# Two paddings that shift the block buffers of a two-layer graph network by 128 bytes in SBUF

## The chip, the cores and the metric

The kernel runs on one core of one Trainium2 chip. Its time is the device time of one execution in microseconds (us). The profile is of one execution and gives, beside its own time, the span from the first to the last instruction.

## The reference

Two message-passing layers over one graph with 625 nodes of 256 features and 20,625 edges sorted by destination. Cut to what matters:

```
# layer 0, per edge (512 hidden, edge features 256)
e    = relu(edge_attr_256 @ We1 + be1) @ We2 + be2
msg  = relu(x[src] + e)
out  = mlp2((1 + eps) * x + segment_sum(msg, dst), Wn1, bn1, Wn2, bn2)
x    = layernorm(x + out)
# layer 1, per edge (256 hidden, edge features 64)
ei   = concat(x[src], edge_attr_64)
msg  = sigmoid(ei @ Wg + bg) * (relu(ei @ W1 + b1) @ W2 + b2)
x    = layernorm(x + layernorm1(segment_sum(msg, dst) + x) * gamma + beta)
```

## The kernel before

The edges are cut into 41 blocks of 512 (the last is shorter); a block is four tiles of 128 edges. Each engine has its own hand-written instruction stream and waits on semaphores; `run_steps` writes the first blocks out, loops over pairs of blocks, and writes the last out. Block buffers come in two halves, q = 0 and 1, for even and odd blocks.

To keep float32 accuracy, TensorE works on split values: a value v is stored as a rounded part in the type fp32r (suffix h) and the rest (suffix l), and a product takes three passes, h\*h, l\*h and h\*l. In a matmul one operand stands still in the array (a "weight load" ahead of it, 128 x 128), the other is streamed past (the "moving" operand).

**Layer 0, one step of TensorE** (`layer0`, L589): `h_mm` (L569) makes the hidden layer of block b: 24 matmuls with a tile of `we1` standing and 512 columns of `xh` or `xl` moving. `z_mm` (L585) makes the second product of block b-1: 48 matmuls with 128 columns of `hh` or `hl` standing and 256 columns of `we2` moving. `scatter` (L553) sums the messages of block b-2 by destination: 24 bf16 matmuls with parts of `mf`, `rf` and `low` standing and the 32 columns of a `onehot` moving. Meanwhile DMAs bring `raw` (2,048 bytes a row) and, gathered by `src`, rows of `xtab` into `xg`; ScalarE makes `xh` from `raw` (L401), GpSimd `xl` (L346), ScalarE `hh` and `hf` (L430, L433), VectorE `hl` (L873), the message (L882) and its split parts (L890, L896).

**Layer 1, one step of TensorE** (`layer1`, L740): `u_mm` (L722, L723: 128 columns of `xh` standing, 256 of `wp_hi` or `wp` moving, 8 matmuls), `th_mm` (L703: tiles of `xg` standing, `ident` moving, 8 transposes; L705, L707: `wp_hi` or `wp` standing, 512 columns of `xh` moving, 4 matmuls), `c_tile` (L735: `hh`, `hl` standing, 256 columns of `w2` moving, 24 matmuls) and the same scatter. In this layer `xh` holds the 64 split edge features, stored in DRAM by layer 0 as `eparts` and loaded by SyncE (L273). Between the layers stands a stretch on the nodes (L641, L651, L661, L670).

**Where the buffers lie.** SBUF tensors are placed one after another in the order of their `sb(...)` lines, each beginning at the next multiple of 32 bytes in its partition. The first large one, `we1_raw`, begins at 16512. What matters below is the place of a tensor's start modulo 256 bytes. Slices within a buffer step by multiples of 512 bytes, so every slice used in the block loops has the start of its tensor.

| tensors | start mod 256, before | after the change |
|---|---|---|
| `we1`, `we2`, `w2`, `wp_hi`, `wp`, `ident`, `ones_f`, `ones_r`, all raw weights | 128 | 128 |
| `iota` (96512) | 0 | 0 |
| `raw` (99072), `xh` (107264), `xl` (115456), `xg` (123648), `mf_gate` (140032), `rf`, `low`, `onehot` (168704) | 0 | 128 |
| `hh` (169280), `hl`, `hf`, `er`, `ex`, `hT` | 64 | 64 |

`pt` (the per-node products stored to `ptab`) lies in `mf_gate`, and `r1T` (hidden values of the nodes) in `xg`.

Of the kernel before, what the change touches and what calls it, by code (L numbers as in the profile page):

```python
# [32 lines left out]
P = 128  # L33
# [62 lines left out]
def gnn_two_layers(nc, x, xT, src, dst, dst_first, efT, eaT, We1, be1, We2, be2, Wn1, bn1, Wn2, bn2, eps,  # L96
                   W1, b1, W2, b2, Wg, bg, gamma, beta, out):
    with ExitStack() as ctx:
        def sb(name, shape, dt=F32):
            return ctx.enter_context(nc.sbuf_tensor(name, shape, dt))  # L100
# [42 lines left out]
        iota = sb("iota", [P, NWIN * WIN])  # L143


        raw = sb("raw", [P, 2, KD, BLK])
        xh = sb("xh", [P, 2, KD, BLK], F32R)
        xl = sb("xl", [P, 2, KD, BLK], F32R)
# [11 lines left out]
        r1T = xg[:, :, :, :].rearrange("p a t d -> p (a t d)")[:, 0:KH * NODES].rearrange("p (k n) -> p k n", k=KH)  # L160
        pt = mf_gate[0:NP, :, :, :, :].rearrange("p g a t d -> p (g a t d)")[:, 0:NT * 2 * D].rearrange("p (t d) -> p t d", t=NT)
        onehot = sb("onehot", [P, 2, TPB, WIN], BF16)
        sb("apart", [P, 16])
        hh = sb("hh", [P, 2, KH, BLK], F32R)
        hl = sb("hl", [P, 2, KH, BLK], F32R)
        hf = sb("hf", [P, 2, BLK])
# [972 lines left out]
```

## Time and profile before

| | |
|---|---|
| median of 3 runs | 847.84 us (847.27 to 848.01) |
| the profiled execution: its own time | 847.31 us |
| its span | 845.4 us |
| TensorE busy | 95% of the span |
| VectorE busy | 76% of the span |
| mean granted TensorE clock | 0.984 of full speed |

TensorE's busy time is not its pace: matmuls overlap, and one shown as 280 ns can follow the one before it by less than half of that. Their pace is read from the distance between starts, or from the chain of work, whose pieces do not overlap and which names how many matmuls each piece holds.

### The profile page before, as it was taken

The numbers are of one execution on the slowest core, as the hardware profiler recorded it, in microseconds if no ns is written. First come the engines' busy times: TensorE is split into PE (matmuls) and PEld (weight loads), VectorE is DVE, ScalarE is ACT, GpSimd is POOL, SyncE is SP. The second block draws the span as 40 slices with busy tenths as digits, with TensorE's granted clock in tenths as the row PEclk, the third lists the DMA queues.
The fourth block names the chain that finished last, engine by engine and source line by source line (L and its number), as shares of the span: only waits on it lengthen the run. The fifth ranks groups of instructions, "written<-read, shape, count | busy, mean of one in ns | idle before, by whom it ended". The sixth has DMA issues, their size and how long they took to land.

```text
span 845.4 us, 19982 instructions
## 1 busy us (share of the span) xinstructions
PE 804.2 (95%) x6958; PEld 733.4 (87%) x6958; DVE 638.3 (76%) x958; ACT 465.7 (55%) x731; POOL 489.9 (58%) x417
## 2 busy tenths in 40 slices
PE   7899999999999999999999998979999999999981
PEld 5789889988998899889988997779999999999981
DVE  5498777677667776776677664449999999999984
ACT  4376665666566656665666543225555555555531
POOL 3577666566656665666566630166676676666600
PEclk9999999999999999999999999989999999999996
DMA  4874433443344334433443220167776766666710
GB/s 155 263 223 138 137 106 101 134 136 102 104 136 136 106 102 133 136 102 104 136 136 106 73 66 24 61 197 203 215 207 199 215 205 199 205 198 206 214 30 31
DMA packets 63703, 120.11 MB, mean 142 GB/s; under 512 B 9980, under 2 KB 31590, under 8 KB 63671
## 3 DMA queue, kind: packets, MB, share of 16 engines
q0 software_dynamic: 20864, 63.89, 27.3%
q1 hardware_dynamic: 42374, 55.82, 21.4%
q8 instruction: 17, 0.28, 0.1%
q14 instruction: 16, 0.12, 0.0%
q10 hardware_dynamic: 432, 0.00, 0.0%
HBM read 106.50 MB, written 13.18 MB: 142 GB/s over the span
## 4 chain that ended last, share of the span: by engine, by line
PE 85%; DMA 5%; DVE 3%; issue 3%; POOL 1%; SPq 0%; ACT 0%; DVEq 0%; ACTq 0%; POOLq 0%
PE bank L585 26%; PE bank L569 13%; PE u_banks L569 12%; PE bank L735 12%; PE bank L553 6%; PE bank L703 4%; PE u_banks L722 3%; PE bank L705 2%; PE bank L707 2%; PE u_banks L723 2%; DMA xg<-ptab,src_all 1%; DMA be2b<-in_be 1%; POOL xg L337 1%; PE bank L604 1%; DMA xtab<-yn 1%
## 5 line engine op out<-in xcount | busy, mean ns | idle before, releaser
L337 POOL DMA_INDIRECT xg<-ptab,src_all x162 | 171.4, 1058 | 92.8 <-DVE mf_gate L997 42.1
L337 POOL DMA_INDIRECT xg<-xtab,src_all x162 | 170.7, 1054 | 56.5 <-issue 40.3
L585 PE MATMUL bank<-we_h,hh 128*128 128x256 f32 x648 | 181.3, 280 | 0.0
L585 PE MATMUL bank<-we_l,hh 128*128 128x256 f32 x648 | 181.1, 280 | 0.0
L585 PE MATMUL bank<-we_h,hl 128*128 128x256 f32 x648 | 180.8, 279 | 0.0
L346 POOL TENSOR_TENSOR xl<-raw,xh 128x1024 fp32r<-128x1024 f32 (+1 forms) x40 | 94.4, 2361 | 121.0 <-ACT xh L401 121.0
L873 DVE TENSOR_TENSOR hl<-hf,hh 128x512 fp32r<-128x512 f32 (+1 forms) x164 | 116.6, 714 | 60.3 <-ACT hf L433 60.0
L585 PEld LDWEIGHTS bank<-we_h,hh 128*128 128x128 f32 x648 | 121.7, 188 | 2.0 <-issue 0.4
L439 ACT ACTIVATE mf_gate<-mf_gate 128x512 f32<-128x512 f32 x81 | 51.2, 633 | 130.2 <-DVE mf_gate L882 128.4
L585 PEld LDWEIGHTS bank<-we_l,hh 128*128 128x128 f32 x648 | 121.4, 187 | 1.6
L585 PEld LDWEIGHTS bank<-we_h,hl 128*128 128x128 f32 x648 | 121.5, 188 | 0.0
L896 DVE TENSOR_TENSOR low<-rf 128x512 bf16<-128x512 f32 x81 | 106.6, 1316 | 0.1
L882 DVE TENSOR_TENSOR mf_gate<-bank,xg 128x512 f32<-128x512 f32 x81 | 55.9, 691 | 52.5 <-PE bank L585 50.8
L501 ACT ACTIVATE hh<-bank 128x512 fp32r<-128x512 f32 (+1 forms) x82 | 48.6, 593 | 80.2 <-PE bank L707 80.2
L890 DVE TENSOR_TENSOR rf<-mf_gate 128x512 f32<-128x512 f32 x81 | 71.1, 877 | 28.6 <-ACT mf_gate L439 28.6
L735 PE MATMUL bank<-w_h,hh 128*128 128x256 f32 x324 | 90.7, 280 | 0.4 <-ACT bank L510 0.4
L735 PE MATMUL bank<-w_l,hh 128*128 128x256 f32 x324 | 90.8, 280 | 0.0
L735 PE MATMUL bank<-w_h,hl 128*128 128x256 f32 x324 | 90.4, 279 | 0.0
L569 PE MATMUL bank<-xh,we_h 128*128 128x512 f32 (+1 forms) x164 | 68.9, 420 | 9.2 <-issue 3.7
L430 ACT ACTIVATE hh<-bank,be1c 128x512 fp32r<-128x512 f32 (+1 forms) x82 | 56.0, 683 | 37.1 <-PE bank L569 33.2
L510 ACT ACTIVATE bank<-b2b 128x512 f32<-128x512 f32 x81 | 48.7, 602 | 41.5 <-DVE mf_gate L1029 36.8
L569 PE MATMUL bank<-xl,we_h 128*128 128x512 f32 (+1 forms) x164 | 64.9, 396 | 0.0
(133 smaller groups left out, 2071.7 us busy)
## 6 DMA issues: line engine op xcount, KB each, us to landing
raw<-in_efT SPq DMA_DIRECT2D x40, 512.0 KB, 4.1
eparts<-ex SPq DMA_DIRECT2D x80, 128.0 KB
xh<-eparts SPq DMA_DIRECT2D x40, 256.0 KB
er<-in_eaT SPq DMA_DIRECT2D x80, 64.0 KB
xg<-xtab,src_all POOLq DMA_INDIRECT x162
xg<-ptab,src_all POOLq DMA_INDIRECT x162
ptab<-mf_gate SPq DMA_DIRECT2D x5, 250.0 KB
wn<-in_Wn SPq DMA_DIRECT2D x2, 512.0 KB
```

The source lines that it names most:

```text
L337: nc.gpsimd.indirect_dma_start(xg[:, q, t, 0:width], None, table, bass.IndirectOffsetOnAxis(ap=src_all[:, b * TPB + t:b * TPB + t + 1].bit ...
L346: nc.gpsimd.tensor_tensor(xl[:, q, :, 0:e], raw[:, q, :, 0:e], xh[:, q, :, 0:e].bitcast(F32), ALU.subtract).then_inc(L[0]["lo_done"], 1)
L430: nc.scalar.activation(hh[:, q, m, 0:e], bank[m][:, 0:e], ACT.Relu, bias=be1c[:, m:m + 1])
L439: nc.scalar.activation(mf[:, q, tiles, :], mf[:, q, tiles, :], ACT.Relu).then_inc(L[0]["relu_done"], 1)
L553: mm = nc.tensor.matmul(bank[6 + u][:, f * WIN:(f + 1) * WIN], part, onehot[:, u, t, :], start=(t == 0 and n == 0), stop=(t == tiles_of(b) ...
L569: mm = nc.tensor.matmul(bank[m][:, 0:e], we1[w][:, k, m * P:(m + 1) * P], v[:, q, k, 0:e], start=(n == 0), stop=(n == len(passes) - 1))
L585: mm = nc.tensor.matmul(bank[4 + c][:, (t % 2) * D:(t % 2 + 1) * D], v[:, q, k, t * P:(t + 1) * P], we2[w][:, k, :], start=(n == 0), stop= ...
L735: mm = nc.tensor.matmul(bank[4 + c][:, (t % 2) * D:(t % 2 + 1) * D], lhs, rhs, start=False, stop=(n == len(passes) - 1), skip_group_check= ...
L873: nc.vector.tensor_tensor(hl[:, q, m, 0:e], hf[:, m % 2, 0:e], hh[:, q, m, 0:e].bitcast(F32), ALU.subtract).then_inc(L[0]["hl_done"], 1)
L882: nc.vector.tensor_tensor(mf[:, q, 2 * c:2 * c + 2, :], bank[4 + c][:, :].rearrange("p (t d) -> p t d", t=2), xg[:, q, 2 * c:2 * c + 2, 0: ...
L890: nc.vector.tensor_tensor(rf[:, q, tiles, :], m, upper(m), ALU.subtract).then_inc(L[0]["rest_done"], 1)
L896: nc.vector.tensor_tensor(low[:, q, tiles, :], rf[:, q, tiles, :], upper(rf[:, q, tiles, :]), ALU.subtract).then_inc(L[0]["mp2_done"], 1)
```

## The change

Two allocations that nothing reads or writes. `ahead` puts 128 bytes in front of `raw`; `apart`, which stood in front of `hh` with 64 bytes, gets 192. All tensors from `raw` to `onehot` begin 128 bytes later. All from `hh` on begin 256 bytes later, that is at the same place modulo 256. The instructions, their order, their waits and the DMAs are the same on every engine; only addresses differ. The last tensor, `off_i`, ends at about 221,800 bytes of its partition.

```diff
         iota = sb("iota", [P, NWIN * WIN])
 
 
+        sb("ahead", [P, 32])
         raw = sb("raw", [P, 2, KD, BLK])
         xh = sb("xh", [P, 2, KD, BLK], F32R)
         xl = sb("xl", [P, 2, KD, BLK], F32R)
...
         onehot = sb("onehot", [P, 2, TPB, WIN], BF16)
-        sb("apart", [P, 16])
+        sb("apart", [P, 48])
         hh = sb("hh", [P, 2, KH, BLK], F32R)
         hl = sb("hl", [P, 2, KH, BLK], F32R)
```

## Rows read from the trace of the kernel before

**Rows 1.** Who waited for whom, TensorE's waits over the whole span

```profile
engine line waited for: us in total, times, longest us
PE bank L703 <- DMA xg<-ptab,src_all: 5.8, 3, 4.0
PE bank L604 <- issue: 5.4, 2, 2.8
PE bank L569 <- issue: 3.7, 2, 3.6
PE bank L569 <- POOL xl L346: 2.8, 1, 2.8
```

**Rows 2.** Busy time by stretch: the steady part of layer 0 and of layer 1

```profile
core 0: us, PE busy (x) PEld busy (x) DVE busy (x) ACT busy (x) POOL busy (x), PEclk, DMA share, GB/s
120.00:500.00 380.00, 378.30 (x3039) 342.28 (x3036) 270.04 (x382) 237.47 (x380) 241.97 (x189) 1.00 0.41 116
600.00:800.00 200.00, 199.15 (x2122) 189.32 (x2123) 194.48 (x284) 107.77 (x156) 134.09 (x126) 1.00 0.70 205
```

**Rows 3.** Chain of work in layer 0, 60 to 100 us: start us, us, what

```profile
72.32 2.88 PE bank L569 x12
75.20 2.79 PE u_banks L569 x12
77.99 5.65 PE bank L585 x48
83.64 0.61 PE bank L553 x24
```

**Rows 4.** Chain of work in layer 1, 600 to 620 us

```profile
606.65 0.12 PE u_banks L723
...
607.48 0.44 PE bank L703 x4
607.92 0.23 PE bank L705
608.15 0.23 PE bank L707
608.38 0.44 PE bank L703 x4
...
609.28 2.83 PE bank L735 x24
```

**Rows 5.** Timeline of layer 0: start us, us, engine, line, operation

```profile
207.81 0.39 PE L569 MATMUL u_banks<-xh,we_h 128*128 128x512 f32 x1
208.04 0.40 PE L569 MATMUL u_banks<-xl,we_h 128*128 128x512 f32 x1
208.28 0.39 PE L569 MATMUL u_banks<-xh,we_l 128*128 128x512 f32 x1
```

**Rows 6.** Chain of work between the layers and at layer 1's start, 515 to 560 us

```profile
523.95 1.74 PE bank L651 x8
...
535.43 1.72 PE u_banks L670 x4
...
543.50 5.94 DMA ptab<-mf_gate
...
553.48 3.58 DMA xg<-ptab,src_all
```

**Rows 7.** Timeline: four transposes in layer 1, warm-up matmuls near the end

```profile
601.04 0.60 PE L703 MATMUL bank<-ident,xg 128*128 128x128 f32 x4
819.81 2.51 PE L604 MATMUL bank<-ones_f 128*128 128x128 f32 x21
```

**Rows 8.** Groups by line and shape: count, busy us, mean ns of one

```profile
L882 DVE TENSOR_TENSOR mf_gate<-bank,xg 128x512 f32<-128x512 f32 x81 | 55.9, 691 | 52.5 <-PE bank L585 50.8 <-DMA xg<-xtab,src_all 1.6
L792 DVE TENSOR_TENSOR we_l<-we_raw,we_h 128x512 fp32r<-128x512 f32 x2 | 1.3, 683 | 0.0
L401 ACT ACTIVATE xh<-raw 128x1024 fp32r<-128x1024 f32 x40 | 41.8, 1045 | 11.3 <-DMA raw<-in_efT 11.3
L420 ACT ACTIVATE we_h<-we_raw 128x1024 fp32r<-128x1024 f32 x1 | 1.1, 1059 | 0.3 <-DMA we_raw<-in_We 0.3
L1004 DVE TENSOR_TENSOR rf<-mf_gate 128x1024 f32<-128x1024 f32 x40 | 48.8, 1221 | 0.0
L816 DVE TENSOR_TENSOR we_l<-we_raw,we_h 128x1024 fp32r<-128x1024 f32 x1 | 1.2, 1203 | 0.0
```

**Rows 9.** Busy time by stretch: weights loaded at the start; layer 0 under way

```profile
4.00:6.00 2.00, 2.00 (x11) 2.00 (x11) 0.00 (x0) 0.98 (x2) 0.00 (x0) 1.00 1.12 384
36.00:38.00 2.00, 2.00 (x10) 1.64 (x9) 1.84 (x3) 1.37 (x3) 1.54 (x3) 1.00 1.06 397
```

**Rows 10.** Who waited for whom, all engines, 600 to 800 us

```profile
POOL xg L337 <- DVE mf_gate L997: 35.1, 30, 1.8
PE bank L703 <- DMA xg<-ptab,src_all: 0.7, 1, 0.7
```

## The prediction

> **What bounds the kernel now.** I read TensorE's waits first, then the steady stretches, then the chain of work. TensorE waits for hardly anything: the five largest entries are a few us in all, at the starts of the layers [rows 1]. In the steady part of layer 0 it is busy 378.3 of 380 us, in layer 1 199.15 of 200, at the full clock of 2.4 GHz (granted 1.00) in both [rows 2]. The chain of work there is TensorE's own instructions, one behind the other [rows 3, 4]. So the time is the number of matmuls by their distance. VectorE is second: 194.5 of 200 us in layer 1, which leaves it 5.5 us, or 2.75%; in layer 0 it has 110 of 380 us free [rows 2]. Of the others GpSimd comes nearest, with its gathers: in layer 1 it waited 35.1 us out of 200 for VectorE to free `xg`, which is slack of more than 1 us in each step of about 6.4 us [rows 10].
>
> The distances, from pieces of the chain divided by their counts:
>
> - L585, 48 matmuls of 256 columns in 5.65 us: 117.7 ns each [rows 3]. L735, 24 in 2.83: 117.9 [rows 4].
> - L569, 24 matmuls of 512 columns in 2.88 + 2.79 us: 236 ns, of which the first is longer; the second dozen alone gives 232.5 [rows 3].
> - L705 and L707: 230 ns for 512 columns; L723: 120 for 256 (one piece, good to 10 ns; I go on with 118); L703: 110 [rows 4].
>
> At 2.4 GHz 256 columns are 107 ns and 512 are 213. All fp32r matmuls take about 8 to 10% more than that. Plain fp32 matmuls do not: L670 (512 columns) has 4 in 1.72 us, 430 ns each, and L651 (256) 8 in 1.74, 217 ns, which is two streams of 213 and of 107 with 2 or 3 ns over [rows 6]. So there is something in the fp32r stream that costs 18 to 20 ns in 512 columns. Whether that something is touched by where the operands begin is the question of this change.
>
> **The change, part by part.** No instruction, wait or DMA comes or goes. What changes is the distance modulo 256 bytes between the operands that are read at the same time.
>
> *L585 and L735 (hh, hl standing at 64; we2, w2 moving at 128).* Nothing changes: cost 0. They are 1,944 + 972 matmuls at 118 ns, 344 us of the span.
>
> *L569 (we1 standing at 128, xh/xl moving at 0, afterwards both at 128).* 984 matmuls, 40 full blocks of 24 and a short one of 24, about 229 us. The same question holds for L722 and L723 (xh standing, wp moving: distance 128 becomes 0; 324 matmuls), L705 and L707 (164) and L703 (xg against ident, 324). What the trace says on distance: three cases are in it, and their stretch is the same. Distance 64 (L585, L735) gives 117.7 to 117.9 per 256 columns [rows 3, 4]; distance 128 with the moving operand at 0 gives 232.5 per 512, that is 116.3 per 256 [rows 3]; distance 128 with the moving operand at 128 (L723) gives 120 as rounded [rows 4]. The stretch grows with the columns, 11 ns in 256 and 19 in 512, while each matmul has one weight load of the same size. A clash between the weight load and the moving stream would cost the same in both. This speaks for a cause in the moving stream alone, whatever stands; and that stream runs at about the same pace from 0 (L569) and from 128 (L585, L735). I take 0.
>
> Bounds for distance 0, which these loops never have. From above: the warm-up matmuls of `ones_f` with itself, the nearest row with distance 0: 21 in 2.51 us, less the 0.27 of the last, over 20, is 112 ns; the transposes L703, as long and at distance 128, are (0.60 - 0.27) / 3 = 110 [rows 7]. That is 2 ns in 110, 1.8%. On L569 it is 4.2 ns by 984 = 4.1 us; the touched matmuls of a step of layer 1 are 8 of 118, 4 of 230 and 8 of 110 ns, 2.75 us, and 1.8% of that by 41 blocks is 2.1 us. In all +6.2 us. From below: were the whole stretch gone from the touched matmuls, as in L670 (430 for two streams, 215 for one [rows 6]), L569 would gain 17.5 ns by 984 = 17.2 us, L705 and L707 15 by 164 = 2.5, L722 and L723 about 10 by 324 = 3.2: -23 us. The two sides' likelier part is small: L569's starts lie 0.23 and 0.24 us apart in turn [rows 5], so the trace itself shows two levels about 8 ns apart at one and the same address distance; if all came to the lower, the mean falls by some 4 ns, or 3.9 us.
>
> *Scatter (L553).* `mf`, `rf`, `low` and `onehot` all shift together, so their distance stays; 24 in 0.61 us [rows 3]. Cost 0.
>
> *VectorE, ScalarE, GpSimd.* They read and write the shifted tensors. The trace has the same operation at both places. Additions of 512 elements: 691 ns with `xg` and `mf_gate` at 0 (L882), 683 with all three operands at 128 (L792). 1,024 elements: 1,221 at 0 (L1004), 1,203 at 128 (L816). ScalarE's copy of 1,024: 1,045 at 0 (L401), 1,059 at 128 (L420) [rows 8]. So within 1.5% either way, and hidden behind TensorE; VectorE in layer 1 would have to lose its 2.75% before TensorE waits [rows 2]. Cost 0; without that cover, 1% of VectorE's layer 1 would be some 2.5 us. GpSimd's L346 has no counterpart at 128; it ends long before its result is needed, since TensorE waited for it once, at the start [rows 1].
>
> *DMA.* `raw`, the gathers into `xg`, layer 1's loads into `xh` and the store of `pt` begin or end at 128 instead of 0. The loads of the weights go to 128 already, and they run fast: 384 GB/s at a share of 1.12 and 397 at 1.06, or 343 and 375 GB/s for a full share; the steady stretches, whose destinations are at 0, give 116 / 0.41 = 283 and 205 / 0.70 = 293 [rows 9, 2]. The packets are of other sizes, but nothing says that 128 is slow. I take 0. The bound from above: an eighth more on what is on the path, the 5.94 us of the store to `ptab` and the 3.58 of the first gather's landing [rows 6], is +1.2 us, and in the loops it stays in GpSimd's slack [rows 10].
>
> The Trainium skill has a rule that speaks against the change here: "DMA: Bandwidth & Descriptors", section "How a descriptor splits into AXI transactions", says that a descriptor which does not start at a multiple of 256 bytes begins with a transaction from the boundary below and pays for the unused bytes. By it a row of 2,048 bytes at 128 would be 9 transactions and 68 beats where it was 8 and 64, an estimate of 6% on the transfers touched; by that rule layer 1's DMA share would be about 0.74, still under 1, and the sum would be larger by about 0.6 us. The rates of the rows, highest where the destination is at 128, do not bear it out.
>
> **Sum.** 847.31 us of the profiled execution, of which 845.4 are span, plus 0. That execution lies 0.5 us under the median of the runs, 847.84. I forecast 847.8 us.
>
> **Rivals.**
>
> *Slower: distance 0 is the worst case.* If SBUF delivers to two reads at once only when they fall in different places within 256 bytes, weights and moving stream that begin alike would now meet all the time in L569, L722, L723, L705 and L707. For it: the 112 against 110 ns [rows 7]; the fp32r stretch shows that reading is near some limit. Against it: the stretch goes with columns, not with weight loads. Price by the row: +6.2 us, 854.0; it decides from 1.7 ns per L569 matmul on (984 by 1.7 is 1.7 us, 0.2%). A clash that costs more than the row shows would go beyond.
>
> *Faster: the stretch depends on the place of the moving stream or on the distance.* For it: L569's alternating distances show a level that is reached half the time [rows 5]; L585 and L735, whose moving operand lies at 128, hold one level. Price: all at the lower level, -3.9 us in L569 and about -0.5 in layer 1, 843.4. Against it: the mean at 0 (116.3 per 256 columns) is no worse than at 128 (117.7), a fixed part of 2 or 3 ns per matmul explaining the rest. In layer 1 VectorE would stop the gain at 2.75%.
>
> *Slower by DMA.* The rule above with a late first gather: +0.6 to +1.2 us, 848.4 to 849.0, below what can be told from no change (about 0.2%, 1.7 us). It is part of "same".
>
> **How the numbers follow.** No change, with or without the DMA's us: 0.46, own range 846.3 to 849.3. Slower through TensorE: 0.28. Faster: 0.26. Each of the last two has about one in three beyond its price, since the limit behind the stretch isn't known; so the range goes from just below the faster price, 842.0, to just above the slower, 855.0, and leaves out some 2 in 10.
>
> **What the changed profile would show.** If I am right: the chain's pieces of L569 x12 stay at 2.79 to 2.90 us, L585 x48 at 5.65, L735 x24 at 2.83, and TensorE's waits stay short. If distance matters: L569's pieces move while L585's and L735's, whose places are kept, do not; L705, L707, L722 and L723 move with L569. If the DMA rule holds: the same GB/s at a higher DMA share in both steady stretches, and longer landings at layer 1's start. The prediction is wrong if the pace of L569 depends on the places of its operands after all, or if VectorE loses more than 2.75% in layer 1: then TensorE would show waits for VectorE where it has none.

## The result and the profile after

The changed kernel takes 839.87 us (median of 4 runs, 839.37 to 840.25) against 847.92 for the kernel before: a ratio of 0.9899, 95% interval 0.9885 to 0.9914. It is 1.0% faster; I had forecast no change, and the time lies below my range.

The head of the page after (busy us, share, instructions), and the two steady stretches (columns as in [rows 2]):

```profile
span 838.4 us, 19982 instructions
PE 796.8 (95%) x6958; PEld 730.1 (87%) x6958; DVE 635.9 (76%) x958; ACT 466.1 (56%) x731; POOL 500.9 (60%) x417
...
120.00:500.00 380.00, 378.39 (x3079) 346.11 (x3080) 271.63 (x386) 239.07 (x383) 249.14 (x190) 1.00 0.39 116
600.00:800.00 200.00, 198.32 (x2144) 188.29 (x2141) 195.49 (x284) 108.33 (x158) 135.45 (x125) 1.00 0.69 206
```

Against [rows 2]: TensorE is busy as before in layer 0, 378.39 of 380 us, and gets 3,079 matmuls done where it did 3,039 (a part of this is where the window cuts the blocks). The same engine at the same granted clock runs faster. The DMA share did not rise at 116 and 206 GB/s.

The chain of work after, in layer 0 (line numbers are one higher than before, so L570 is the former L569, L586 L585, L736 L735):

```profile
302.21 2.72 PE u_banks L570 x12
304.93 5.65 PE bank L586 x48
310.58 0.61 PE bank L554 x24
311.18 0.11 issue
311.30 3.02 PE bank L570 x12
314.32 2.72 PE u_banks L570 x12
317.04 5.65 PE bank L586 x48
322.69 0.61 PE bank L554 x24
323.30 2.82 PE bank L570 x12
```

and in layer 1:

```profile
603.26 2.72 PE bank L736 x24
...
609.63 2.83 PE bank L736 x24
...
615.92 2.72 PE bank L736 x24
```

Against [rows 3]: the second dozen L569 matmuls of a block takes 2.72 instead of 2.79 us, that is 226.7 ns each instead of 232.5. L585 is at 5.65 as before. Against [rows 4] there is something that the change should not touch by its own words: L735, whose operands both kept their place, takes 2.72 us in some blocks and 2.83 in others. Counted over the trace, 25 of the 38 inner blocks are at 113.3 ns a matmul and 13 at 117.8; before, all are at 117.8.

The other matmuls whose distance went from 128 to 0 did not get faster. L722 and L723 (256 columns) stay within 1 ns, L703 at 110. L705 and L707 move 512 columns, as L569 does (here L706 and L708):

```profile
608.26 0.24 PE bank L706
608.50 0.24 PE bank L708
```

In [rows 4] they are at 0.23 us each; after, at 0.23 or 0.24. From the start of the last transpose ahead of L705 to the start of what follows L707, the median is 573 ns before and 574 after.

Where the 7.0 us of span went, by where pieces of the chain begin. The pieces after are these; for before, the chain has the last L585 piece at 503.91 us, layer 1's first L703 at 557.10 and the last warm-up behind the blocks at 819.55:

```profile
60.53 2.82 PE bank L570 x12
...
499.33 2.82 PE bank L586 x24
...
551.50 1.12 PE bank L704 x4
...
812.51 2.77 PE bank L605 x24
```

Layer 0, from an L569 block near the start (60.37 before, 60.53 after) to its last L585: 443.54 us become 438.80, -4.7, of which L569's pieces are 4.5 and the last full block of L585, faster than the others, 0.2. From there to layer 1's first transposes: 53.19 become 52.17, -1.0, of which the store of `ptab` gives 1.2. Its piece was 5.94 us in [rows 6] and is now:

```profile
539.17 4.71 DMA ptab<-mf_gate
```

Layer 1 to its end: 262.45 become 261.01, -1.4; the 25 fast blocks of L735 would give 25 by 0.104 = 2.6, while TensorE's idle time in this part rose by 1.5 us, from 3.25 to 4.72. In the 200 us of the steady stretch it is 1.68 us instead of 0.85, and all of the rise is one wait for a gather, 0.7 us in [rows 10]:

```profile
PE bank L704 <- DMA xg<-ptab,src_all: 1.5, 1, 1.5
```

The rest is the start (+0.2).

### The profile page after: what moved, and what is told of

It is laid out like the page before. It is cut to its first block, busy times and chain, and to the rows that moved or that the text cites. A ratio compares the mean times of both kernels' runs of the same rounds, so it can differ in the third digit from the quotient of the medians.

```text
span 838.4 us, 19982 instructions
## 1 busy us (share of the span) xinstructions
PE 796.8 (95%) x6958; PEld 730.1 (87%) x6958; DVE 635.9 (76%) x958; ACT 466.1 (56%) x731; POOL 500.9 (60%) x417
## 4 chain that ended last, share of the span: by engine, by line
PE 84%; DMA 5%; DVE 4%; issue 3%; POOL 2%; SPq 0%; ACT 0%; DVEq 0%; ACTq 0%; POOLq 0%
PE bank L586 27%; PE bank L570 14%; PE u_banks L570 12%; PE bank L736 11%; PE bank L554 5%; PE bank L704 4%; PE u_banks L723 2%; PE bank L706 2%; PE bank L708 2%; DMA xg<-ptab,src_all 2%; POOL xg L338 2%; PE u_banks L724 2%; DMA be2b<-in_be 1%; PE bank L605 1%; DMA xtab<-yn 1%
## 5 line engine op out<-in xcount | busy, mean ns | idle before, releaser
L338 POOL DMA_INDIRECT xg<-ptab,src_all x162 | 174.3, 1076 | 87.1 <-issue 41.7
L338 POOL DMA_INDIRECT xg<-xtab,src_all x162 | 178.6, 1103 | 56.9 <-issue 39.5
L586 PE MATMUL bank<-we_h,hl 128*128 128x256 f32 x648 | 181.2, 280 | 0.0
L586 PE MATMUL bank<-we_h,hh 128*128 128x256 f32 x648 | 180.8, 279 | 0.0
L586 PE MATMUL bank<-we_l,hh 128*128 128x256 f32 x648 | 180.7, 279 | 0.0
L586 PEld LDWEIGHTS bank<-we_l,hh 128*128 128x128 f32 x648 | 121.8, 188 | 1.5
L586 PEld LDWEIGHTS bank<-we_h,hh 128*128 128x128 f32 x648 | 121.2, 187 | 1.5
L586 PEld LDWEIGHTS bank<-we_h,hl 128*128 128x128 f32 x648 | 121.6, 188 | 0.0
L897 DVE TENSOR_TENSOR low<-rf 128x512 bf16<-128x512 f32 x81 | 104.9, 1295 | 0.1
L736 PE MATMUL bank<-w_h,hh 128*128 128x256 f32 x324 | 90.0, 278 | 0.5 <-ACT bank L511 0.5
L736 PE MATMUL bank<-w_h,hl 128*128 128x256 f32 x324 | 89.8, 277 | 0.0
L736 PE MATMUL bank<-w_l,hh 128*128 128x256 f32 x324 | 89.8, 277 | 0.0
L570 PE MATMUL bank<-xh,we_h 128*128 128x512 f32 (+1 forms) x164 | 68.8, 419 | 10.1 <-issue 4.3
L570 PE MATMUL bank<-xh,we_l 128*128 128x512 f32 (+1 forms) x164 | 64.9, 396 | 0.0
```

The lines of the kernel that those rows point to most:

```text
L338: nc.gpsimd.indirect_dma_start(xg[:, q, t, 0:width], None, table, bass.IndirectOffsetOnAxis(ap=src_all[:, b * TPB + t:b * TPB + t + 1].bit ...
L570: mm = nc.tensor.matmul(bank[m][:, 0:e], we1[w][:, k, m * P:(m + 1) * P], v[:, q, k, 0:e], start=(n == 0), stop=(n == len(passes) - 1))
L586: mm = nc.tensor.matmul(bank[4 + c][:, (t % 2) * D:(t % 2 + 1) * D], v[:, q, k, t * P:(t + 1) * P], we2[w][:, k, :], start=(n == 0), stop= ...
L736: mm = nc.tensor.matmul(bank[4 + c][:, (t % 2) * D:(t % 2 + 1) * D], lhs, rhs, start=False, stop=(n == len(passes) - 1), skip_group_check= ...
L897: nc.vector.tensor_tensor(low[:, q, tiles, :], rf[:, q, tiles, :], upper(rf[:, q, tiles, :]), ALU.subtract).then_inc(L[0]["mp2_done"], 1)
```

## The experiments

All are the kernel before with other paddings, except the last three, which are the changed kernel with other instructions. Later runs of the kernel before spread more than the first ones (844.8 to 850.5 us), so ratios within 0.2% of 1 say little and I read the pace of TensorE in each trace: ns per matmul over a block's inner matmuls, as median over the inner blocks. There is one trace of each version. L569 runs at two levels in turn, one for even and one for odd blocks: 232.3 and 233.3 ns before (mean 232.8), 228.5 and 226.7 after (mean 227.4). So its median falls on one of the two, and 232.4 against 233.3 in the table is no difference: e4 has the places of the kernel before. Where the table gives a number for a place, it is the start modulo 256; `we1`, `we2`, `w2` lie at 128 unless said.

| run | xh, xl | hh, hl | L569, ns | L585, ns | L735, ns (fast blocks) | ratio to before (95%) |
|---|---|---|---|---|---|---|
| before | 0 | 64 | 232.4 | 117.8 | 117.8 (0 of 38) | 1 |
| changed | 128 | 64 | 226.7 | 117.8 | 113.3 (25) | 0.9899 (0.9885-0.9914) |
| e1, all +128 | 128, we1 0 | 192, we2 0 | 232.4 | 117.8 | 117.8 (0) | 0.9985 (0.9966-1.0003) |
| e2, xh and xl alone | 128 | 64 | 226.7 | 117.8 | 117.8 (5) | 0.9932 (0.9912-0.9952) |
| e3, xg to onehot alone | 0 | 64 | 232.4 | 117.8 | 117.8 (0) | 0.9974 (0.9953-0.9995) |
| e4, hh on +256 | 0 | 64 | 233.3 | 117.8 | 117.8 (0) | 0.9998 (0.9986-1.0010) |
| e10, we1 alone | 0, we1 0 | 64 | 227.7 | 117.8 | 117.8 (0) | 0.9941 (0.9921-0.9960) |
| e7 | 64 | 64 | 233.3 | 117.8 | 117.8 (0) | 1.0009 (0.9997-1.0021) |
| e12 | 96 | 64 | 233.3 | 117.8 | 115.5 (19) | 0.9983 (0.9967-0.9999) |
| e11 | 160 | 64 | 233.2 | 117.8 | 117.8 (0) | 0.9989 (0.9971-1.0007) |
| e8 | 192 | 64 | 229.5 | 117.8 | 117.8 (0) | 0.9961 (0.9943-0.9980) |
| e5 | 128 | 128 | 226.7 | 120.0 | 120.0 (0) | 1.0012 (1.0000-1.0024) |
| e6 | 128 | 0 | 226.7 | 120.0 | 118.5 (0) | 0.9998 (0.9982-1.0014) |
| e9 | 128 | 192 | 227.1 | 117.8 | 113.5 (27) | 0.9913 (0.9887-0.9938) |

### Is it the distance, or the place itself?

Theory D: what counts is the distance modulo 256 between the operand that stands and the one that moves in the same stream of matmuls. Rival A: the absolute place of the moving stream. Every tensor moved alike keeps all distances:

```diff
+        sb("ahead_we1_raw", [P, 32])
         we1_raw = sb("we1_raw", [P, KD, HID])
```

> All tensors from we1_raw on begin 128 bytes later, so every distance between operands is that of the kernel before, and every absolute place modulo 256 is new (weights at 0, xh at 128, hh at 192). If the distance between the standing and the moving operand sets the pace (theory D): as before, 848 us within 2, the L569 matmuls 229 to 241 ns apart, mean 232.5, L735 117.8. If the absolute place of the moving stream sets it (rival A): L569, whose moving xh and xl now lie at 128, goes to 227 ns, -5 us or more, about 842.

Measured 846.62 us, ratio 0.9985. The chain of this run in layer 0:

```profile
300.22 2.88 PE bank L570 x12
303.10 2.79 PE u_banks L570 x12
305.89 5.65 PE bank L586 x48
```

The moving `xh` lies at 128 as in the changed kernel, and L569 has the 2.79 us of before. Rival A falls for L569.

### Which tensors carry it?

```diff
+        sb("ahead_xh", [P, 32])
         xh = sb("xh", [P, 2, KD, BLK], F32R)
         xl = sb("xl", [P, 2, KD, BLK], F32R)
+        sb("ahead_xg", [P, 32])
         xg = sb("xg", [P, 2, TPB, 2 * D])
```

> Only raw stays and only xh and xl move to 128 modulo 256; xg to onehot are moved by 256 bytes and hh on by 256, so they keep their place modulo 256. Theory D and rival A alike: the whole gain of the change, 840 us within 2, L569 at 227 ns. If part of the gain came from xg, mf_gate or onehot (rival R: other engines or the transposes): only part of it, 842 to 846.

Measured 842.46 us, ratio 0.9932, the largest part of the gain. The chain in layer 0 and, the only fast piece within 60 us of layer 1, L735 (here L737):

```profile
301.85 2.72 PE u_banks L571 x12
304.57 5.65 PE bank L587 x48
...
644.67 2.72 PE bank L737 x24
651.05 2.83 PE bank L737 x24
```

L569's whole gain is there. L735's is nearly not: 5 fast blocks against 25. The whole gain of the change had been expected, 840 us within 2; this is only part of it.

The rest of the buffers alone (a pad of 32 elements ahead of `xg`, `apart` at 48):

> raw, xh and xl stay at 0; xg, mf_gate, rf, low and onehot move to 128; hh keeps its place modulo 256. Theory D and rival A: 848 us within 2, L569 as before at 232.5; L735 stays at 117.8 if its gain came from xh, and shows its 113.3 in some blocks if it came from the transposes of xg ahead of it. Rival R: a gain of 2 to 6 us here.

Measured 845.9 us, ratio 0.9974 with an interval that ends at 0.9995; L569, L585 and L735 as before (2 blocks of L585 ran at 113.3). The gain of about 2.2 us is that of rival R in the expectation, and matmuls explain little of it. The larger part is the store of `ptab`, which reads `mf_gate`, here at 128. In this run, and in e2, where `mf_gate` kept its place:

```profile
544.09 4.54 DMA ptab<-mf_gate
```

```profile
540.46 5.66 DMA ptab<-mf_gate
```

Over all 17 traces this piece goes with the start of `mf_gate`: 5.56 to 5.99 us at 0 (before, e2, e4, e10), 6.15 at 64 (e7), and 4.50 to 4.74 in the twelve with 96, 128, 160 or 192. That explains about 1.4 us of the run; the rest is within what one trace and the spread leave open. The ratios just below 1 of e1 and e11, which have the short store and no faster matmuls, fit this.

The control, with nothing but 256 bytes more ahead of `hh` (`apart` at 80):

> Only hh and all behind it begin 256 bytes later, at the same place modulo 256. Theory D and rival A: nothing, 848 us within 1.5, L735 at 117.8 in all blocks. If a longer period than 256 bytes matters (rival P), L735 goes to 113.3 here: -2.5 us or more, about 845, with L569 as before.

Measured 848.72 us, ratio 0.9998: moving `hh` by a whole 256 bytes changes nothing.

So shifting `xg` to `onehot` or `xh` and `xl` apart gives 0 and 5 fast blocks of L735, both together 25. L735's operands are in none of them.

### The same distance from the other side

Instead of `xh` and `xl`, the standing operand of L569 moves to meet them:

```diff
+        sb("ahead_we1", [P, 32])
         we1 = [sb(f"we1_{n}", [P, KD, HID], F32R) for n in "hl"]
+        sb("ahead_we2", [P, 32])
         we2 = [sb(f"we2_{n}", [P, KH, D], F32R) for n in "hl"]
```

> The kernel before with only we1 moved, from 128 to 0 modulo 256 (all from we2 on begins 256 bytes later). xh and xl stay at 0. If L569's pace hangs on the distance between its own two operands (theory D as it stands after the scan): 226.7 ns per 512 columns in most blocks, as in the changed kernel, about -4.5 us in layer 0, 843 to 844 us, with nothing of the message buffers moved. If what counts is where xh and xl lie against a third party (raw, xg, the writers): 232.4 ns and 848.

Measured 844.03 us, ratio 0.9941. The chain in layer 0:

```profile
300.81 2.84 PE bank L571 x12
303.65 2.72 PE u_banks L571 x12
306.37 5.65 PE bank L587 x48
```

`xh` and `xl` lie at 0 as before and no message buffer has changed its place modulo 256, and L569 has the 2.72 us. With e1 this shows it from both sides: L569's pace hangs on the distance between its own two operands.

### A scan of the distance for L569

Pads ahead of `raw` of 16, 24, 40 and 48 elements, with `apart` chosen so that `hh` stays at 64.

> The buffers from raw to onehot at 64 modulo 256, hh as before: distance 64 between we1 and xh. Theory D: L569 at a pace of its own for this distance. If each step of distance costs in the same way as in L585 (117.8 per 256), 233 to 235.5 ns and 848 to 850 us; if only distance 128 is slow for a moving stream of 512 columns, 226.7 and 840 us.

> The buffers from raw to onehot at 192 modulo 256, hh as before: distance 64 on the other side. Theory D in its plain form (only the size of the distance counts): as the run at 64 within 1.5 us. If the order counts (which of the two reads is ahead), the two differ in L569's spacing by some ns, up to 6 us in all: 840 to 850 us.

> As the run at 160, on the other side: the buffers from raw to onehot at 96 modulo 256. Smooth function: between 226.7 (128) and 233.3 (64), 230 ns, 842 to 846 us. Equal starts a case of their own: 233 ns, 847 to 849 us.

> The buffers from raw to onehot at 160 modulo 256, 32 bytes past the changed kernel's place, hh as it was. Scan of L569 so far by the start of xh: 0: 232.4, 64: 233.3, 128: 226.7, 192: 229.5 ns. If the pace is a smooth function of the distance: 227 to 229.5, 840 to 844 us. If equal starts are a case of their own: 229 to 233, 844 to 848 us.

Measured 849.36, 845.07, 847.08 and 847.07 us. L569's second dozen in the chain, for `xh` at 64, then at 192, then at 160:

```profile
305.34 2.80 PE u_banks L570 x12
```

```profile
303.04 2.75 PE u_banks L570 x12
```

```profile
304.69 2.80 PE u_banks L570 x12
```

Neither a smooth function nor one of the size of the distance: equal starts 226.7, 32 bytes off on either side 233.2 to 233.3, 64 bytes off 233.3 on one side (64) and 229.5 on the other (192), 128 off 232.4 (233.3 in e4). Of the expectations, "only the size of the distance counts" failed at 192, and "equal starts are a case of their own" held at 96 and 160. At 192, L722 and L723 also ran faster, 0.11 us a piece instead of 0.12, 114.8 ns in the median.

### Does distance 0 help the other products too?

If distance 0 were good as such, the largest group of all, L585 with 206 us, should fall to 113.3 ns. The changed kernel without the second pad puts `hh` at 128:

```diff
-        sb("apart", [P, 48])
         hh = sb("hh", [P, 2, KH, BLK], F32R)
```

> The changed kernel without the pad in front of hh: hh, hl and all behind them begin at 128 modulo 256 too, so distance 0 to we2 and w2 as well. Theory D, made sharper (distance 0 is the one at which fp32r matmuls run at 226.7 ns per 512 and 113.3 per 256 columns): L585 and L735 go to 113.3 ns, 2,916 matmuls by 4.5 ns less the part of L735 that is there already, 9 to 13 us below the changed kernel, 828 to 831 us. Rival L (a level is entered by the timing of what runs ahead, the distance is only one hand in it): no such fall, 838 to 845 us, L585 at 117.8 in most blocks.

Measured 848.9 us, ratio 1.0012. The sharper theory was wrong, and by its sign:

```profile
303.67 2.72 PE u_banks L569 x12
306.39 5.75 PE bank L585 x48
```

L585 is slower at distance 0, 120.0 against 117.8 ns, and L735 went to 120.0 as well (2.88 us for 24). It costs 1,944 by 2.2 = 4.3 us in L585, and in L735 all that the changed kernel had won and about 2 us more. The distance that is best for L569 is no better than the worst for L585 and L735.

> As the changed kernel, but hh and hl at 0 modulo 256: distance 128 to we2 and w2, that which L569 had before. Theory D: L585 and L735 as slow as L569 was, with spacing that varies, 116 to 119 ns per 256 columns: within 3 us of the changed kernel, 838 to 843 us, L569 at 226.7. Rival L says the same of L585; the two differ on the run with distance 0.

Measured 848.17 us, ratio 0.9998, where 838 to 843 had been expected: L585 at 120.0 and L735 at 118.5.

> The changed kernel with hh and hl at 192: distance 64 to we2 and w2 on the other side. The scan so far has L585 at 120.0 ns for hh at 0 and at 128 and at 117.8 for 64. If only the size of the distance counts: 117.8 again and 840 us. If 192 has a pace of its own, by the likeness to L569, where 192 lies between the best and the worst: 113 to 120 ns, 827 to 848 us.

Measured 841.78 us, ratio 0.9913: L585 at 117.8 and L735 fast in 27 of 38 blocks, as in the changed kernel. For L585 `hh` at 64 and at 192 is alike, and better than at 0 and 128.

Two things these runs do not separate. `hh` was moved alone or with everything (e1: `hh` 192, `we2` 0, 117.8 ns), never `we2` alone; so for L585 and L735 the start of `hh` by itself, 64 or 192 against 0 or 128, fits every run as well as the distance does. And L585 differs from L569 in more than its width: there the weights stand and the edges move, here it is the other way round. That width is not the whole of it is shown by L705, L707, L722 and L723, which stayed as they were at distance 0.

### One address, two levels: the moment of entry

L735's two levels in one trace, at one set of addresses, need something else than place. In the changed kernel the last full block of L585 also ran at 113.3 ns, the 38 ahead of it at 117.8. I put one matmul more ahead of each L585 block, whose result is overwritten (64 columns, then 128):

```diff
+                    if c == 0:
+                        nc.tensor.matmul(bank[4][:, 0:64], hh[:, q, 0, 0:P], we2[0][:, 0, 0:64], start=True, stop=True)
                     for t in (2 * c, 2 * c + 1):
```

> The changed kernel with one more fp32r matmul of 64 columns ahead of the 48 of each L585 block; its result is overwritten. No place changes, only the moment at which the 48 start relative to the weight loads. If a block's level is entered by timing (rival L): L585 at 113.3 ns in some or all blocks (the short last block has it at these very places), up to -8.3 us against 41 extra matmuls of 60 to 120 ns, +2.5 to +5: 834 to 844 us. If the distance alone sets the level: 117.8 in all full blocks and 842 to 845 us.

> The same with 128 columns in the extra matmul, another moment of entry. Rival L: the share of L585 blocks at 113.3 differs from the run with 64 columns. Distance alone: 117.8 in all full blocks, 842 to 845 us.

Measured 846.52 us (ratio 0.9973, 0.9959 to 0.9987) and 844.42 (0.9952, 0.9936 to 0.9968), both slower than the changed kernel. The last two full blocks of L585 in the changed kernel:

```profile
484.07 5.65 PE bank L586 x48
...
493.28 5.44 PE bank L586 x48
```

with 64 columns more ahead of each block (here L588):

```profile
490.01 5.73 PE bank L588 x48
...
499.35 5.74 PE bank L588 x48
```

and with 128:

```profile
487.93 5.70 PE bank L588 x48
...
497.26 5.71 PE bank L588 x48
```

No place changed, and the last full block, like the short one behind it, lost its fast level: 113.3 became 117.8 ns (the piece also holds some of the extra matmul's time). That is one block of each trace, but a steady one: with `xh` at 128 and `hh` at 64 it is fast in the three traces without the extra matmul (changed, e2, e15) and slow in the two with it. So the entry has very likely a hand in the level. But the other blocks, at 117.8, could not be brought to 113.3 in this way: the gain I had hoped for did not come, and only the price of the extra matmuls did (the e13 trace is of its slowest run, 851.17 us).

L735 points the same way. In these five traces (changed, e2, e13, e14, e15) its first matmul starts 231 or 232 ns behind the last L707 in all 99 fast blocks, and at another distance, mostly 226 to 230 ns, in all 101 slow ones. This goes together; it does not show which is the cause. Nor is 231 or 232 enough at other places: before the change 5 blocks have it and are slow.

Another order of the passes (`hl` first) leaves places and counts alike:

> The changed kernel with the three passes of L585 in the order hl, hh, hh: same matmuls, same places modulo 256, another first operand. Distance alone: L585 at 117.8, 840 us within 1.5. Rival L: possibly another level, and then down to 832 us; a fall or none, since the entry hardly moves, does not decide by itself.

Measured 839.85 us, ratio 0.9908 (0.9887 to 0.9930): the same time as the changed kernel, L585 at 117.8 in all but its last two blocks, L735 fast in 22 of 38. No version beat the changed kernel clearly.

## Why the prediction was wrong

- **What bounds the kernel** held: the time fell by what TensorE's matmuls came closer together, at an unchanged clock and with no new wait worth a us; 1.2 us more came from the store between the layers, where a DMA bounds the time.
- **L585 and L735 at no cost** held for L585 (5.65 us a block before and after) and failed for L735, which gave 2.6 us of faster blocks, of which 1.4 us reached the span. "Nothing changes" was true of its addresses and not of its pace; I had treated a matmul's pace as a property of its own operands. In [rows 4] every block has 2.83 us, so the trace before did not show the second level.
- **L569 at no cost** is the step that failed, and with it the forecast. It measured -5.7 ns in the median and -5.4 in the mean (-3.8 in even blocks, -6.7 in odd ones), about -5.1 us by the 960 matmuls of full blocks, of which -4.5 from 60 us on in the chain. I had argued that the stretch over 213 ns has its cause in the moving stream alone, because distances 64 and 128 gave the same pace per column, and because a clash with the weight load would not grow with the columns. The paces were read rightly; that a clash would not grow with the columns was reasoning and no reading, and the conclusion did not follow: e10 moved only the standing operand, and L569 went from 232.4 to 227.7 ns. The distances in the trace did not include 0, and the pairs compared were of different lines, where the runs show that lines answer differently to distance 0: L569 went down to 226.7 ns, L585 up to 120.0, and L705, L707, L722 and L723 stayed. The last four belong to the same step: they too were put at 0, and for them it held, against the sign "L705, L707, L722 and L723 move with L569". Moving either operand moved the pace (e2, e10), moving both did not (e1).
- **The bound from above**, 112 against 110 ns for distance 0, was taken from plain fp32 matmuls of 128 columns and had the wrong sign for L569 (-5.7 instead of +4.2 ns).
- **The rival "faster"** was the right one, priced at -3.9 us in L569 and 843.4 in all. Its mechanism, that the stretch depends on place or distance and all matmuls come to the lower of two visible levels, was near, but the level reached, 226.7, lies below both that [rows 5] show, and it missed L735. The share of "about one in three beyond its price" did not reach down to 840: the low end of 842.0 was set by the price of a level that the trace happened to show, when my own lower bound, -23 us, said that the limit was unknown. One reading beside it was slightly off, and nothing hangs on it: 8 matmuls of L651 in 1.74 us leave 4 ns over two streams of 107, not 2 or 3.
- **VectorE, ScalarE, GpSimd** held: after, L1004's operation takes 1,223 ns (1,221 before), L997's 1,217 (1,216).
- **DMA at no cost** held in the steady stretches, where GB/s and the DMA share are level, and failed between the layers: the store of `ptab` fell from 5.94 to 4.71 us, 1.2 of the 7.0 us, when its source moved from 0 to 128. So the rule of the Trainium skill on descriptors that start off a multiple of 256 bytes ("DMA: Bandwidth & Descriptors", section "How a descriptor splits into AXI transactions") shows no price here; on this store the trace goes the other way. Why is open.
- **Layer 1's cap by VectorE** was not reached and so not tested: the gain there is about 0.5%, and the cap was put at 2.75%. The idle time of TensorE that came on top in layer 1, 1.5 us, is nearly all waits for gathers (1.8 us became 3.2); none of it is a wait for VectorE in the steady stretch.

What stays open: why distance 0 is best for L569 and not for the other lines, and what in the blocks ahead opens L735's fast level. That shifting `xh` with `xg` opens it in 25 blocks and either alone in 5 or none is measured, as is that it opens in 19 blocks at 96 (e12), where L569 is slow, and in none at 64, 160 and 192. That it works through the moment of entry is only made likely, by e13 and e14 for L585 and by the 231 or 232 ns for L735. Taking the weight load away altogether was not tried.

## What to carry to other kernels

When TensorE is the bound and its matmuls of a 4-byte type follow each other at more than columns over clock, compare the starts of its two operands modulo 256 bytes; padding a buffer is cheap to try, and here it was worth 1% and could lose as much. Scan it for each line, since the best distance for one group of matmuls did nothing for others and slowed a third, and read the pace per block from the chain, not the time alone. Look at the DMAs on the critical path too: the same pad made one of them 1.2 us shorter. Where a trace lacks the value that a change brings (here distance 0), equal results at two other values are no reason for a narrow range.

## What the runs showed of the hardware

- Back-to-back fp32r matmuls with a weight load each ran at a few levels at the full granted clock, as means of a block: 226.7 to 229.5 and 232 to 233 ns for 512 columns (L569), 113.3, 117.8, 118.5 and 120.0 for 256 (L585, L735).
- For L569 the level depends on the distance of the two operands modulo 256, down to steps of 32 bytes (226.7 at 0, 233.2 at 32). For L585 it depends on the start of `hh`, by itself or against `we2`. L705, L707, L722 and L723 did not answer to distance 0.
- The store of `ptab` from SBUF took 5.6 to 6.2 us with its source at 0 or 64 modulo 256 and 4.5 to 4.7 at 96 to 192.
- One set of addresses can run at either of two levels (2.72 and 2.83 us for 24 matmuls, block by block), and where an extra matmul stood ahead of the last full L585 block, that block no longer had its lower level (113.3 ns).
